# Bias rows stored to the output in the first layer, and transposing DMAs for tiles 2 to 47 of the second aggregating layer

### Which function is being tuned?

```python
def _L0_gnn_ref(x, src, dst, W_self, W_neigh, b):          # x: 10000 x 512 f32, 10000 edges, dst sorted
    ...
    h = x
    for l in range(3):
        h_neigh = segment_sum(h[src], dst, num_segments=n) / deg
        rst = relu(h @ W_self[l] + h_neigh @ W_neigh[l] + b[l])
        nrm = sqrt(sum(rst * rst, axis=-1, keepdims=True))
        h = rst / maximum(nrm, EPS)
    return h

x = x + _L0_gnn_ref(_layernorm(x), src, dst, ...)
# a mixture of eight small experts, top two; its last step is a layernorm with gain out_g and bias out_b
x = x + _L0_ffn_ref(_layernorm(x)[None], ...)[0]
```

### What was edited?

The stores of the bias row to the output (79 of 256 KB) move from stage 2, where one is issued each step ahead of the transposing DMA, to steps 4 to 47 of stage 0: one a step in steps 4 to 24, then two or three a step. In stage 2 every tile from 2 to 47 is transposed by a DMA, which is 23 even tiles more; tile 1 goes to TensorE.

```diff
--- before.py
+++ after.py
@@ -156,7 +156,7 @@
 
 def by_dma(t, l):
 
-    return l in (1, 2) and t.t % 2 == 1 and t.t < late_from(l)
+    return (l == 1 and t.t % 2 == 1 or l == 2 and t.t >= 2) and t.t < late_from(l)
 
 
 def dma_tile(n):
@@ -650,9 +650,25 @@
                 sp.wait_ge(s.sev, (t + 1).n)
                 sp.dma_start(Sd0[bass.ds(t.t * P, rows), :], SB[t.slot(2)][0:rows, :]).then_inc(s.s2[t.slot(2)], 16)
 
+            def out_bias(t):
+                if t.t == 0:
+                    sp.wait_ge(s_bload, 16 * 15)
+                rows = P if not (t.t == TN - 1) else NLAST
+                sp.dma_start(out[bass.ds(t.t * P, rows), :], obb[0:rows, :]).then_inc(f3.prior[t.slot(2)], 16)
+
+            def bias_rows(step):
+
+                few = min(step, STEP_INFO + 1) - STEP_EDGES
+                return few + (TN - few) * max(0, step - STEP_INFO - 1) // (STEP_SCATTER - STEP_INFO - 1)
+
+            def out_biases(t):
+                for k in range(bias_rows(t.t), bias_rows(t.t + 1)):
+                    out_bias(Tile(k))
+
             run_plan(TN, [(5, load_x), (-1, store)],
                      [(-2, small_loads, None), (-2, table_starts, None), (-1, load_weight, 2), (0, load_weight, 3)]
-                     + [(WSTEP(m - 1) + 1, load_weight, m) for m in range(4, len(NAMES))])
+                     + [(WSTEP(m - 1) + 1, load_weight, m) for m in range(4, len(NAMES))],
+                     [(STEP_EDGES, STEP_SCATTER, out_biases)])
 
             for l in (1, 2):
                 s = ph[l]
@@ -688,12 +704,7 @@
                     run_tiles(T, [(2, turn_rows), (0, store_early)])
                     store_late = store_self
                 else:
-                    def out_bias(t):
-                        t = t.own
-                        rows = P if not (t.t == TN - 1) else NLAST
-                        sp.dma_start(out[bass.ds(t.t * P, rows), :], obb[0:rows, :]).then_inc(f3.prior[t.slot(2)], 16)
-
-                    run_plan(T, [(2, turn_rows), (0, store_early), (5, load_self), (2, out_bias)],
+                    run_plan(T, [(2, turn_rows), (0, store_early), (5, load_self)],
                              [(max(-3, k - 5), store_late, late_tile(k, 1)) for k in range(LATE[1])], run=1)
             s = ph[3]
             store_last = store_self
@@ -1862,11 +1873,11 @@
                 late_steps = [(max(-3, k - 6), lambda k, l=l: own_late(k, l - 1), k)
                               for k in range(LATE[l - 1])]
                 def turn_odd(t, l=l):
-                    if t.t % 2 == 1 and not by_dma(t, l):
+                    if t.t % 2 == 1 and t.t >= late_from(l):
                         turn(t, l)
 
                 def turn_even(t, l=l):
-                    if t.t % 2 == 0:
+                    if not by_dma(t, l) and (t.t % 2 == 0 or t.t < late_from(l)):
                         turn(t, l)
 
                 run_plan(T, [(1, turn_odd), (0, lambda t, l=l: neigh(t, l)), (1, turn_even),
```

### What did one profiled run look like?

One profiled execution on the slowest core, in us unless ns is written; L12 is line 12 of the kernel. 1 busy time (PEld: TensorE's weight loads), 2 busy tenths in 40 slices (PEclk: granted clock), 3 DMA queues, 4 the chain that ended last, 5 costly groups with the idle time before them and its releaser, 6 DMA issues.

```text
span 2107.5 us, 43053 instructions
## 1 busy us (share of the span) xinstructions
PE 1983.7 (94%) x14767; PEld 1098.9 (52%) x14773; DVE 1673.1 (79%) x4118; ACT 1019.9 (48%) x1801; POOL 1274.4 (60%) x1396
## 2 busy tenths in 40 slices
PE   6999899997999999999999999998899999999996
PEld 2444444443444444444444444444577777777774
DVE  7678986655777777776888878885699999999985
ACT  4444333333344344443444444554677776777751
POOL 2884116774566666664444444444578888888865
PEclk9999999998999999999999999999999999999999
DMA  6664348984887877864878887765778999899963
GB/s 205 171 169 132 123 139 135 145 126 113 194 195 195 189 202 194 193 191 148 244 245 250 245 250 234 223 219 184 216 165 176 176 186 170 178 179 180 172 100 49
DMA packets 307454, 379.27 MB, mean 180 GB/s; under 512 B 176825, under 2 KB 176999, under 8 KB 307239
## 3 DMA queue, kind: packets, MB, share of 16 engines
q1 hardware_dynamic: 246423, 211.09, 42.2%
q0 software_dynamic: 60816, 165.43, 32.1%
HBM read 175.81 MB, written 165.31 MB: 162 GB/s over the span
## 4 chain that ended last, share of the span: by engine, by line
PE 45%; POOL 24%; issue 12%; DVE 8%; DMA 7%; ACT 4%; SPq 0%; POOLq 0%; DVEq 0%; ACTq 0%
PE psY L580 20%; PE psS L580 18%; DMA w_n<-HH 5%; POOL out_dram L924 4%; POOL node_info L759 4%; POOL X L852 3%; PE psT L1799 2%; POOL zr L915 2%; POOL slot_table L759 2%; POOL G L836 2%; POOL area L836 2%; PE psY L1900 1%; POOL scl L905 1%; DVE R L1495 1%; PE psA L1859 1%
## 5 line engine op out<-in xcount | busy, mean ns | idle before, releaser
L580 PE MATMUL psY<-w_n,HT 128*128 128x512 f16 x1884 | 438.8, 383 | 31.6 <-DVE HT L1369 22.0
L580 PE MATMUL psS<-w_s,HT 128*128 128x512 f16 x1884 | 432.2, 379 | 0.0
L580 PEld LDWEIGHTS psY<-w_n,HT 128*128 128x128 f16 x1884 | 183.1, 99 | 265.2 <-DVE HT L1369 33.2
L1015 ACT ACTIVATE RR<-R 128x512 f32<-128x512 f32 x237 | 149.5, 631 | 311.3 <-DVE R L1495 311.2
L580 PEld LDWEIGHTS psS<-w_s,HT 128*128 128x128 f16 x1884 | 180.3, 98 | 199.4 <-issue 0.5
L868 POOL DMA_INDIRECT y_rows<-YB,poutT x158 | 161.8, 1024 | 197.8 <-DVE YB L1376 162.9
L1386 DVE SCALAR_TENSOR_TENSOR SB<-psS,downs,bias 128x512 f32<-128x512 f32 x237 | 177.7, 750 | 65.6 <-PE psS L580 64.8
L580 PE MATMUL psS<-w_w,raw 128*128 128x512 f16 x948 | 217.5, 379 | 0.8 <-ACT raw L1108 0.8
L861 POOL TENSOR_TENSOR scl<-ssm,halfpow 128x1 f32<-128x1 f32 x158 | 88.9, 562 | 195.0 <-DVE ssm L1513 195.0
L1376 DVE SCALAR_TENSOR_TENSOR YB<-psY,YB 128x512 f16<-128x512 f32 x237 | 162.6, 686 | 50.3 <-ACT YB L982 50.3
L1026 ACT ACTIVATE HH<-RR,scl 128x512 f16<-128x512 f32 x158 | 114.0, 722 | 150.4 <-POOL scl L861 150.4
(11 more groups left out here) (312 smaller groups left out, 4085.0 us busy)
## 6 DMA issues: line engine op xcount, KB each, us to landing
self_rows<-SB SPq DMA_DIRECT2D x236, 256.0 KB, 2.7
Sl<-self_rows SPq DMA_DIRECT2D x158, 256.0 KB
area<-in_x_dram SPq DMA_DIRECT2D x78, 256.0 KB, 4.1
y_rows<-YB SPq DMA_DIRECT2D x78, 256.0 KB
out_dram<-obb SPq DMA_DIRECT2D x78, 256.0 KB, 4.2
raw<-in_L_gnn_W_neigh_dram SPq DMA_DIRECT2D x12, 256.0 KB, 3.4
raw<-in_L_gnn_W_self_dram SPq DMA_DIRECT2D x12, 256.0 KB, 3.8
y_rows<-YB,poutT POOLq DMA_INDIRECT x158
```

What stands on the lines that cost most here:

```text
L580: mm = eng.matmul(acc, lhs[:, a, c, :], w[:, bpart, c, :], start=(c == 0 and n == 0), stop=(stop and c == KC - 1 and n == 2))
L1015: act.activation(RR[i][:, :], R[i][:, :], ACT.Relu).then_inc(s.rr, 1)
```

### How fast was the old version?

| what | value |
|---|---|
| time of the profiled execution | 2109.54 us |
| its span | 2107.5 us |
| PE busy, whole span | 1983.7 us (94%) |
| DVE, ACT, POOL busy | 79%, 48%, 60% |
| PE busy in 1100 to 1200, 1200 to 1300 us (stage 2) | 100.00 and 97.97 us |
| DVE busy in the same two stretches | 80.90 and 80.80 us |
| PE busy in 0 to 150, 150 to 300, 300 to 450 us (stage 0) | 130.50, 142.87, 149.08 us |
| DMA share in the same three | 0.63, 0.45, 0.87 |
| DMA share in 600 to 700 (stage 1), 1100 to 1200 us (stage 2) | 0.82, 0.82 |
| hardware DMA queue q1 in 640 to 880 us (stage 1: 40 self stores, 20 transposing DMAs) | 30.7% |
| idle time of PE's weight loads for the transposing DMA, 640 to 880 us | 12.1 us, 11 times, longest 1.9 us |

### What was expected?

TensorE was taken to bound stage 2, busy 98 to 100 of every 100 us. 2106.8 - 9.9 (22 turns of 0.45 us) + 1 (bias stores in stage 0) = 2098 us, range 2088 to 2122.

### What happened to the run time?

Change in run time: -0.39%.

The changed kernel takes 2099.6 us (median) against 2106.6 us before; the medians are 7.0 us apart. The ratio of the runs is 0.9961, with a 95% interval of 0.9951 to 0.9971, which is 6 to 10 us, middle 8.2 us. So it is faster, by less than 1%.

The account below looks back on a forecast made before the run.

Parts of the forecast that it names:

- The sum: Whole kernel: 2106.8 us, less 9.9 for 22 turns in stage 2, plus 1 for stores in stage 0, gives 2098 us.
- VectorE's saved copies: Stage 2: 22 copies by VectorE go too, but VectorE, busy 81 of every 100 us, doesn't bound this stage.
- The transposing DMA's latency: Stage 2: losing the store queued right ahead should hold it near 6 us, with 6.3 us there for it.
- few waits: Stage 2: products seldom wait for a transposing DMA, so nearly the whole 9.9 us is gained.
- The load of the DMA engines: Stage 2: 42 stores out and 22 transposing DMAs in bring the engines' load from 82% to about 90%.
- The prediction's two prices: Estimate from stage 1's q1 share: 11 engine-us for a plain 256 KB transfer, 36 for a transposing DMA.
- The strongest way to the other side: Stage 2: at 90% load transposing DMAs take 7.6 us, 46 tiles lose 23 us: about 2130 us; over 1% slower: 0.17.
- the stretched steps that the prediction feared: Stage 2: the chain from aggregation over the DMA to the product stretches each step from 5.7 to about 6.2 us.
- The stores in stage 0: Stage 0: 58 stores take about 41 us of all engines between 155 and 300 us; 1 us counted as lost.

### Why was the prediction right, and where it was not?

**The main cause.** The kernel got about 8 us faster (2099.6 us against 2106.6, ratio 0.9961, interval 0.9951 to 0.9971; 0.9974 and 0.9964 in two repeats) because TensorE, which is busy without a gap in the middle of stage 2 (190.0 of 190 us, before and after), no longer does the eight transposes of 22 tiles, a turn each. They cost 0.45 us a tile from start to start, 9.9 us in all, and stage 2 became 9.6 us shorter in the trace (447.0 to 437.4 us from its first aggregation to TensorE's last turn, and 437.1 to 437.5 in every other run with these tiles transposed by DMA and no store ahead of it).

**The sum: right.** The prediction took 22 turns of 0.45 us off and added 1 us for the stores in stage 0, 2098 us; 2099.6 us were measured. That VectorE's saved copies bring nothing was also right: with an operation of 0.73 us put back on VectorE for each of those tiles, in the place of the copy of 0.68 us, the kernel took 2099.0 us, and stage 2 was as short.

**The transposing DMA's latency: right in its reason, too long in its size.** It was said that losing the store of the bias row queued right ahead would hold the latency near 6 us, with some 6.3 us to spend. It was a median of 3.7 us, at most 4.7, with 5.9 us to spend. The 6.3 us were read where one of the two steps still held a turn; its 0.45 us go with it. A latency of 6 us would not have fitted into 5.9, so that few waits were rightly expected was in part luck: the room was overrated by 0.4 us and the latency by over 2, and the two errors offset each other. Even in the kernel before, with the store ahead, the DMA landed after a median of 4.7 us, at most 5.3, in stage 2. That the store ahead matters was right and is shown: with the tiles turned by DMA and the store left ahead of it, the median was 4.8 us, the longest 6.7 us, 8 products waited for 7.5 us in sum, stage 2 took 442.5 us, and the kernel gained only 2.7 us (interval of the ratio 0.9973 to 1.0001). With the same stores issued right behind the transposing DMA, no product waited in stage 2, which took 437.2 us. The Trainium skill says in DMA: Bandwidth & Descriptors, section "Two DMAs through the same engine are not ordered", that within one queue of one DMA engine descriptors start in order. The runs agree with that order: 4.8 us to landing behind a store, 4.0 us ahead of it, at a DMA share of 0.96 to 0.98.

**The load of the DMA engines: wrong.** The step that failed is "42 stores out and 22 transposing DMAs in bring 82% to about 90%", with 11 engine-us for a plain transfer and 36 for a transposing one. An engine-us is one us of one of the 16 DMA engines. The share was 0.82 in the middle of stage 2 (1060 to 1250 us) after, 0.83 before. From the share there with only the stores moved (0.65), a store costs 0.18 x 190 x 16 / 33 = 17 engine-us and a transposing DMA 0.17 x 190 x 16 / 17 = 30 (estimates), and 33 of the one out nearly cancel 17 of the other in. The prediction's two prices came from setting stage 1's hardware queue beside stage 2's, although in stage 1 the software queue takes 48% of the engines' time against 27%. A transfer has no fixed price here: beside 34 transposing DMAs the same stores cost 0.15 x 190 x 16 / 33 = 14 engine-us each (share 0.82 without them, 0.97 with them).

**The strongest way to the other side: its condition was wrong too.** At 90% load the latency was to rise to stage 1's 7.6 us on every tile. At a share of 0.98 in stage 2, with the stores behind, it had a median of about 4 us and a longest of 5.4 us, and TensorE was busy for 190.0 of 190 us. A high DMA share by itself made no product wait. In stage 1 the fear was nearer the truth: with its even tiles transposed by DMA as well, 32 turns fewer gave no gain (2103.6 us against 2099.0 of the changed kernel with one VectorE operation a tile more, on the same chip), and the waits for these DMAs rose from 22.2 to 35.9 us; but stage 1 did not get longer either (485.8 us against 490.6), so the stretched steps that the prediction feared weren't there.

**The stores in stage 0: 1 us was counted.** With only the stores moved there, two series gave ratios of 1.0001 (0.9990 to 1.0012) and 1.0019 (1.0008 to 1.0031), so about 2 us, though not surely more than the 1 us counted. It fits 9.9 - 2 = 8. Where in stage 0 the 2 us are isn't shown: the time to the first aggregation of stage 1 scatters from 502.5 to 508.2 us, with and without the stores, a slower chip aside. The kernel that leaves the stores in stage 2 behind the transposing DMA had lower medians than the changed kernel, by 7.2 and 2.9 us on two chips, with intervals that overlap, in the first pair barely; that it is better is likely, not shown.

### What carries over to other kernels?

Work moved from the bounding engine to a DMA paid its start-to-start time only where the DMA landed within the steps that lie between its issue and its use: 0.45 us a tile in stage 2 (3.7 us of 5.9), nothing in stage 1 (a median of 6.5 us, with waits at 36 products). Where it is tight, look first at what is issued on the same queue just ahead of the urgent transfer: putting a 256 KB store behind it instead of ahead took away all waits of stage 2 at an unchanged share of 0.97 to 0.98, without moving the store to another stage. Look at the longest latency and not only at the median: 4.8 us in the median fitted into 5.9, and 8 products waited. To judge a change of half a per cent, compare the length of the stage that it touches.

### What did the runs show of the hardware?

A DMA share near 1 was no sign of a limit by itself: the middle of stage 2 ran at 0.98 and 280 GB/s with TensorE never idle, while stage 1 ran at 0.82 and 196 GB/s with 21 waits for a transposing DMA. The same transposing DMA of 128x1024 f16 landed after a median of 3.7 us in stage 2 and 6.8 us in stage 1 of one execution (changed kernel, at the same share of 0.82).

Eight transposes of 128x128 on TensorE took 0.45 us from the start of the first to the start of the next product, 56 ns each, with a granted clock of 1.00 around them; the record of a single one lasts 219 ns (median). The Trainium skill, TensorE: Matmul & The Clock Gate, section "Part 4: PE-mode transpose", gives about 275 ns for one in a kernel. That is to be set beside the 219 ns, and the measurement decides; what a turn costs the path is the 56 ns from start to start, as the transposes overlap.

The issue of the transposing DMA took 1.5 us on its queue right behind the store, and 1.2 us without one ahead of it. One chip ran the kernel before at 2124.7 us against 2107.9 and 2108.0 in the other two series; in its two traces the time to the first aggregation of stage 1 is 523.2 and 525.7 us against 502.5 to 508.2 elsewhere, and stage 2 is no longer. In stage 0 GpSimd waits 33.7 and 42.6 us there for its own scatters to the slot table, against 18.2 to 25.9 us in the other nine traces. Of those nine, the two with the longest of these waits (24.2 and 25.9 us) are also the two in which stage 0 ends last (507.7 and 508.2 us).
